# Pieces of the Pool split paced by DVE, and two contexts transposed by DMA, in a decoder layer

### Which function is being tuned?

```python
q = (text_hidden @ Wq).reshape(B, T_text, N_HEADS, HEAD_DIM).transpose(0, 2, 1, 3)     # B=8, T_text=56, 16 heads
k = (vision_tokens @ Wk).reshape(B, T_vis, N_KV_HEADS, HEAD_DIM).transpose(0, 2, 1, 3) # T_vis=1500, width 128
...
scores = jnp.einsum('bhtd,bhsd->bhts', q, k) / scale
mask = vision_mask[:, None, None, :]
scores = jnp.where(mask, scores, -jnp.inf)
attn = jax.nn.softmax(scores, axis=-1)
...
out = jnp.einsum('bhts,bhsd->bhtd', attn, v)
...
return out @ Wo
```

### Which lines change?

Pool's work inside the loop (contexts 3 to 7) is cut in three pieces of four blocks, a cast and a subtraction each, and piece u of context b waits for DVE's low half number 7(b-2)+u+1. The spreading of a mask waits for a low half as well, instead of for the last tile that used the buffer. Contexts 0 to 2 are still split ahead of the loop, now in pieces that follow each other at once. The halves of contexts 0 and 1 are transposed by the sync queue's DMA ahead of the loop, four transposes of 128 x 1536 f16; PE's transposes of them and the copies of ACT and DVE are gone. The PSUM banks of the fills ahead of the loop keep their places.

```diff
@@ FRONT
          ("aoT", 2, "a"), ("WvT", 2, "a"), ("proj", 4, "v"), ("W2", 4, "b"), ("x1T", 2, "b"),
-         ("cT", NB, "av"), ("W2", 4, "b"), ("Qt", 6, "b")]
+         ("W2", 4, "b"), ("Qt", 6, "b")]
@@ context_at_step
     c, j = n // QT + 1, n % QT
-    if c == 1:
-        at = {4: (0, 6), 5: (1, 7), 6: (2, 6)}
-    elif c % 2:
+    if c % 2:
         at = {2: (0, 7), 3: (1, 7), 6: (2, 6)}
     else:
         at = {4: (0, 6), 5: (1, 6), 6: (2, 6)}
-    return (c, *at[j]) if c < B and j in at else None
+    return (c, *at[j]) if 2 <= c < B and j in at else None
@@ sync engine
             def load_context(b, part):
                 if b >= 1:
-                    sp.wait_ge(ctx_split, b)
+                    sp.wait_ge(ctx_split, NB * (b - 1) + part + 1)
...
+            def transpose_whole(b):
+
+                sp.wait_ge(ctx_split, NB * (b + 1))
+                for hl in range(2):
+                    sp.dma_start_transpose(cT[:, b, hl, :].rearrange("p (k t) -> p k t", t=P),
+                                           c16[:, b, hl].rearrange("p k d -> p (k d)")).then_inc(cT_dma[b], 16)
+
             for part in range(3):
                 load_context(1, part)
+            transpose_whole(0)
             load_mask(1)
             for part in range(3):
                 load_context(2, part)
+            transpose_whole(1)
             load_mask(2)
             for part in range(3):
                 load_context(3, part)
@@ gpsimd
+            def split_blocks(b, u):
+
+                blocks = slice(TB * u, TB * (u + 1))
+                nc.gpsimd.tensor_copy(c16[:, b % 4, 0, blocks], c_in[:, blocks]).then_inc(ctx_high, 1)
+                pool.wait_ge(ctx_high, NB * b + u + 1)
+                nc.gpsimd.tensor_tensor(c16[:, b % 4, 1, blocks], c_in[:, blocks], c16[:, b % 4, 0, blocks],
+                                        ALU.subtract).then_inc(ctx_split, 1)
+
             def split_context(b):
+
+                pool.wait_ge(ctx_dma, 64 * (b + 1))
+                for u in range(NB):
+                    split_blocks(b, u)
+
+            def split_in_loop(b):
+
                 pool.wait_ge(ctx_dma, 64 * (b + 1))
                 if b >= 4:
                     pool.wait_ge(pv_done, 2 * b - 6)
-                nc.gpsimd.tensor_copy(c16[:, b % 4, 0], c_in).then_inc(ctx_high, 1)
-                pool.wait_ge(ctx_high, b + 1)
-                nc.gpsimd.tensor_tensor(c16[:, b % 4, 1], c_in, c16[:, b % 4, 0], ALU.subtract).then_inc(ctx_split, 1)
+                for u in range(NB):
+                    pool.wait_ge(p_low, QT * (b - 2) + u + 1)
+                    split_blocks(b, u)
 
             def spread_mask(b):
 
                 pool.wait_ge(mask_dma, 16 * (b + 1))
                 if b >= 2:
-                    pool.wait_ge(masked, QT * (b - 1))
+                    pool.wait_ge(p_low, QT * (b - 1) + 4)
...
-            split_context(3)
+            split_in_loop(3)
             for b in range(2, B):
                 spread_mask(b)
                 if b + 2 < B:
-                    split_context(b + 2)
+                    split_in_loop(b + 2)
@@ tensor engine, ahead of the loop
-            pe.wait_ge(ctx_split, 1)
...
-            for u in range(NB):
-                transpose_context(fill("cT", u).bitcast(F16), 0, u).then_inc(filled, 1)
             for i in LATE_W2:
                 multiply_W2(i)
@@ score
-                if j == 0 and b >= 1:
-                    pe.wait_ge(cT_copied, NB * b)
+                if j == 0 and b < 2:
+                    pe.wait_ge(cT_dma[b], 32)
+                if j == 0 and b >= 2:
+                    pe.wait_ge(cT_copied, NB * (b - 1))
@@ scalar engine, ahead of the loop
-            for u in mine("cT"):
-                copy_cT(0, u, take("cT", u).bitcast(F16)).then_inc(emptied_a, 1)
@@ vector engine, ahead of the loop
-            for u in mine("cT"):
-                nc.vector.tensor_copy(cT[:, 0, :, P * TB * u:P * TB * (u + 1)],
-                                      take("cT", u).bitcast(F16).rearrange("p (s k) -> p s k", s=2)).then_inc(emptied_v, 1)
```

More of the change, by code:

```diff
@@ L79, with __init__ @@
 LATE_HEADS = QH - FIRST_HEADS
+LAST_FILLS = 10
 class Fills:
-    def __init__(self, plan):
+    def __init__(self, plan, ahead, skipped):
         self.where, self.by = {}, []
@@ L89, in __init__, with earlier @@
             self.by += [engines[i % len(engines)] for i in range(n)]
+        self.bank = [(f + skipped * (f >= len(self.by) - ahead)) % 8 for f in range(len(self.by))]
+    def earlier(self, f):
+        same = [g for g in range(f) if self.bank[g] == self.bank[f]]
+        return same[-1] if same else None
     def at(self, name, i=0):
@@ L326, in decoder_kernel @@
         dT_dma = [sem(f"dT_dma{k}") for k in range(2)]
+        cT_dma = [sem(f"cT_dma{k}") for k in range(2)]
         cT_trans, cT_copied = sem("cT_trans"), sem("cT_copied")
@@ L359, in decoder_kernel @@
         y_added, shift_set, out_act = sem("y_added"), sem("shift_set"), sem("out_act")
-        front = Fills(FRONT)
+        front = Fills(FRONT, LAST_FILLS, NB)
         def front_wait(eng, name, i=0):
@@ L593, in fill @@
                 f = front.at(name, i)
-                if f >= 8:
-                    g = f - 8
+                g = front.earlier(f)
+                if g is not None:
                     if front.takes("v", g):
@@ L599, in fill @@
                         pe.wait_ge(emptied_a, front.emptied("a", g))
-                return ps[:, f % 8, :]
+                return ps[:, front.bank[f], :]
             for i in range(4):
@@ L808, in next_context @@
                 if u == 0:
[L809 to L818, removed]
+                    pe.wait_ge(ctx_split, NB * (c + 1))
+                    pe.wait_ge(oT_low, 2 * (c - 2) + 1 if bank == 6 else 2 * (c - 3) + 2)
+                elif u == 2 and c % 2:
                     pe.wait_ge(pair_sum, c - 2)
                 else:
-                    pe.wait_ge(cT_copied, NB * (c - 1) + u)
+                    pe.wait_ge(cT_copied, NB * (c - 2) + u)
                 transpose_context(ps[:, bank].bitcast(F16), c, u).then_inc(cT_trans, 1)
@@ L831, in weigh @@
                         pe.wait_ge(oT_low, g - 1)
-                    if g % 2 == 0 and g // 2 + 1 < B:
-                        pe.wait_ge(cT_copied, NB * (g // 2 + 1))
+                    if g >= 2 and g % 2 == 0 and g // 2 + 1 < B:
+                        pe.wait_ge(cT_copied, NB * (g // 2))
                     if g % 4 == 3 and g // 2 + 2 < B:
-                        pe.wait_ge(cT_copied, NB * (g // 2 + 1) + 2)
+                        pe.wait_ge(cT_copied, NB * (g // 2) + 2)
                     if g >= 4 and g % 4 < 2:
@@ L859, in project @@
                     last.then_inc(proj_done, 1)
-            for u in range(NB):
-                front_wait(pe, "cT", u)
             for n in range(TILES):
@@ L1248, in _ @@
                     c, u, bank = context_at_step(n)
-                    act.wait_ge(cT_trans, NB * (c - 1) + u + 1)
+                    act.wait_ge(cT_trans, NB * (c - 2) + u + 1)
                     copy_cT(c, u, ps[:, bank].bitcast(F16)).then_inc(cT_copied, 1)
```

### Where does the old version spend its time?

How to read it: one execution, slowest core, us unless ns; L and a number is a source line. 1 busy time by engine, 2 the same in 40 slices (tenths; PEclk the granted TensorE clock), 3 DMA queues, 4 the chain that set the end, 5 groups by cost and what they waited for, 6 DMA issues and landing times.

```text
span 448.2 us, 7664 instructions
## 1 busy us (share of the span) xinstructions
PE 420.6 (94%) x2812; PEld 244.4 (55%) x2812; DVE 350.8 (78%) x673; ACT 280.4 (63%) x378; POOL 63.5 (14%) x60
## 2 busy tenths in 40 slices
PE   7999999599999998998999999999988999999992
PEld 5698644245455454454555456555875555555551
DVE  4598669999999879899999998879679555555444
ACT  4547749969968659868859888758533333333333
POOL 4152510600060050050050010000300000000000
PEclk9999999989999999999999999999999999999997
DMA  8952327899999999999999999989999999999301
GB/s 265 371 134 57 86 70 134 157 182 198 220 197 186 179 174 198 221 190 185 213 198 202 161 202 191 198 142 198 194 282 209 253 229 273 256 247 251 69 0 42
DMA packets 234765, 83.03 MB, mean 185 GB/s; under 512 B 194472, under 2 KB 234216, under 8 KB 234472
## 3 DMA queue, kind: packets, MB, share of 16 engines
q1 hardware_dynamic: 234490, 82.31, 91.1%
q10 hardware_dynamic: 238, 0.23, 0.1%
HBM read 33.83 MB, written 0.46 MB: 77 GB/s over the span
## 4 chain that ended last, share of the span: by engine, by line
PE 59%; DVE 21%; DMA 8%; SPq 6%; issue 2%; ACT 2%; DVEq 0%; ACTq 0%
PE ps L844 10%; DVE ra L1524 9%; DVE ra L1499 7%; DMA ra<-ra 7%; PE ps L1059 6%; PE ps L1086 5%; PE ps L1017 5%; PE ps L801 3%; PE ps L803 3%; PE ps L802 3%; PE ps L894 3%; PE ps L1070 3%; PE ps L856 3%; SPq L425 2%; PE ps L771 2%
## 5 line engine op out<-in xcount | busy, mean ns | idle before, releaser
L1524 DVE SCALAR_TENSOR_TENSOR ra<-ra,rr 128x1500 f16<-128x1500 f32 x56 | 109.8, 1961 | 8.2 <-DMA ra<-ra 7.7
L844 PE MATMUL ps<-ra,c 128*128 128x448 f16 x504 | 103.2, 352 | 3.7 <-DVE oT L1532 2.7
L1218 ACT ACTIVATE ra<-ra,nm 128x1500 f32<-128x1500 f32 x56 | 86.5, 1545 | 27.5 <-DVE nm L1499 27.5
L1499 DVE CUSTOM_DVE_ANT_0 ra<-ps,rb 128x1500 f32<-128x1500 f32 x56 | 96.3, 1720 | 6.5 <-PE ps L803 4.7
L1227 ACT ACTIVATE ra<-ra,rr 128x1500 f16<-128x1500 f32 x56 | 86.0, 1536 | 16.6 <-issue 16.6
L844 PEld LDWEIGHTS ps<-ra,c 128*128 128x128 f16 x504 | 48.3, 98 | 48.4 <-issue 5.2
L801 PE MATMUL ps<-rb,rc 128*128 128x500 f16 x168 | 63.7, 379 | 4.9 <-ACT rb L1196 4.9
L803 PE MATMUL ps<-rb,rc 128*128 128x500 f16 x168 | 63.5, 378 | 0.0
L802 PE MATMUL ps<-rb,rc 128*128 128x500 f16 x168 | 63.3, 377 | 0.0
L1314 ACT ACTIVATE rb<-ps 128x96 f32<-128x96 f32 x32 | 8.0, 250 | 51.7 <-PE ps L1059 51.7
L529 POOL CAST c<-rb 128x1536 f16<-128x1536 f32 x8 | 11.7, 1464 | 140.2 <-DMA rb<-in_ctx 130.3
(11 more groups left out here) (212 smaller groups left out, 565.2 us busy)
## 6 DMA issues: line engine op xcount, KB each, us to landing
ra<-in_L_ffn_w_gate SPq DMA_DIRECT2D x6, 768.0 KB, 5.6
ra<-in_L_ffn_w_up SPq DMA_DIRECT2D x6, 768.0 KB, 8.8
ra<-in_L_ffn_w_down SPq DMA_DIRECT2D x6, 768.0 KB, 10.6
rb<-in_ctx SPq DMA_DIRECT2D x16, 256.0 KB
ra<-in_L_xattn_Wq SPq DMA_DIRECT2D x1, 2048.0 KB, 10.0
ra<-in_L_xattn_Wo SPq DMA_DIRECT2D x1, 2048.0 KB, 17.9
ra<-ra SPq DMA_TRANSPOSE x124, 4.3
rb<-in_ctx SPq DMA_DIRECT2D x8, 192.0 KB
```

Source lines behind the costliest of these rows:

```text
L844: last = nc.tensor.matmul(o, c16[:, (g // 2) % 4, ch, t, :], PT[:, ph, t, cols], start=(t == 0 and ch == 0 and ph == 0), stop=(t == KT - 1 ...
L1218: nc.scalar.activation(sc[:, n % 3, :], sc[:, n % 3, :], ACT.Exp, bias=nm[:, n % 3:n % 3 + 1], scale=-1.0, accum_out=rs[:, n % 3:n % 3 + 1 ...
L1499: nc.vector.tensor_tensor_reduce(out=sc[:, n % 3, :].rearrange("p (k s) -> p k s", s=KB), in0=ps[:, NB * (n % 2):NB * (n % 2 + 1), 0:KB], ...
L1524: nc.vector.scalar_tensor_tensor(PL[:, m % 2, 0:SK], sc[:, m % 3, :], rr[:, m % 3:m % 3 + 1], PH[:, m % 2, 0:SK], ALU.mult, ALU.subtract). ...
```

### How long did it take before?

| | |
|---|---|
| measured time | 448.86 us, median of 3 (447.99 to 452.42) |
| profiled execution | 449.92 us, span 448.2 us, mean granted PE clock 0.991 |
| busy | PE 420.6, DVE 350.8, ACT 280.4, POOL 63.5 us |
| L1524, low half of p | x56, 109.8 us, mean 1961 ns |
| L1499, mask and extreme | x56, 96.3 us, mean 1720 ns |
| DMA queue 1, share of 16 engines | 91.1% |
| first score matmul, last of the loop's weighing | 55.06 us, about 310 us |

### What was predicted before the run?

The prediction took the cross-attention loop as bound by DVE up to about 91 us and by PE late, the lead changing hands between. Terms 3.5 + 2 + 1.3, about 7 us, gave 442.0 us, range 437.5 to 446.5.

### Faster or slower?

Faster: a run takes 0.72% less time than it did.

The changed kernel takes 447.32 us (median of 13 runs, 444.44 to 448.28) against 449.62 us of the kernel before beside it (13 runs, 447.99 to 452.45); the ratio is 0.9928, with a 95% interval of 0.9910 to 0.9947. By that ratio it is 3.2 us (the two medians differ by 2.3), where about 7 were forecast, and 447.32 us lies above the stated range, which ended at 446.5. The profiled executions have spans of 445.1 and 448.2 us, so the two traces show 3.1 us.

The account below looks back on a forecast made before the run.

Parts of the forecast that it names:

- DVE and Pool do not share the stretch of a low half, and a paced third of a split fits beside the mask instruction: In the loop: a third, about 0.5 us cast and 1.04 subtraction, 1.6 with semaphore, fits beside DVE's 1.72 us L1499.
- Each time it meets a subtraction: In the loop, DVE's low half of p costs 4.3 to 4.4 us instead of 1.79 whenever it meets a Pool subtraction.
- the collisions counted, three low halves and 7.6 us: Three long low halves on the chain give back about 2.5 us each, 7.6 of DVE.
- 3.5 us come back between 116 and 250 us, since PE has 7.6 us of gaps there: Loop, 116 to 250 us: PE is nearly full, with 7.6 us of gaps, so only 3.5 us is counted back.
- The first tiles give 2 us, from Pool's split and mask and from ACT's three copies: First tiles, bound by DVE: Pool's split and mask and ACT's three copies of the second context leave, 2 us.
- PE loses 1.3 us of transposes ahead of the loop: Ahead of the loop: PE loses three groups of transposes at 0.45 us, 1.3 us in all; its matmuls follow closely.
- The added transposes fall where DMA is little used: Ahead of the loop: the four added DMA transposes fall where DMA is little used, and their data is early.
- The forecast's way to the slow side, a queue held up by Pool's later pieces: Sync queue, waiting for Pool pieces, delays p's transposes five times about 1.5 us: 456 us; slower by over 1%, 0.04.

### Why the forecast of 7 us was wrong: the later stalls' gain went to the transposes

**The main cause.** The loop runs over 56 tiles of query rows; tile times are the starts of DVE's mask instruction. The change took all collisions of Pool with DVE out of the loop (56 low halves of p at 1778 ns instead of 1961, 10.2 us of DVE), and the 48 tiles from tile 7 to tile 55 became only 0.66 us shorter, because where DVE ran ahead it met a full queue: the one that transposes p by DMA. The shortest step of DVE from tile to tile is 3.73 us, and two transposes, 1.85 us each when they follow each other, are 3.7. DVE's wait for them grew from 7.7 to 16.5 us as its own work shrank, and PE's gaps between 90 and 310 us stayed (7.7 us before, 8.5 after). The queue is full in stretches only: the mean step from tile 7 to tile 55 is 4.5 us, and the queue itself waited for other engines 26 us of these 218 before and 32 of 217 after. With the low half's transposes cut to a twelfth, and PE's work kept the same, the changed kernel took 439.23 instead of 447.32 us, and there the pacing was worth 7.3 us against whole, unpaced splits (446.49 us), 4.7 of them behind tile 7. With full transposes the pacing was worth 2.3 us by the medians (447.32 against 449.59 us; 3.1 by the ratios to the kernel before), and 1.3 behind tile 7. The Trainium skill, *DMA: Bandwidth & Descriptors*, section "DMA Transpose (X-bar)", has these transposes reorder data by a crossbar on the write side of the DMA; no run here tells the crossbar from the DMA engines or from the queue that issues them.

Point by point:

- *DVE and Pool do not share the stretch of a low half, and a paced third of a split fits beside the mask instruction.* Right in the main. Before, the low half that began at 125.77 us took 4.31 us beside a subtraction of 3.11 us from 125.40 on; after, none of 56 is over 1.782 us. The mask instruction stayed at 1720 ns with Pool beside it. "Each time it meets a subtraction" was too much: the low half at 79.51 us began ahead of the subtraction and took 1.77 us, and there the subtraction took 4.60 us instead of 3.10. And the collisions counted, three low halves and 7.6 us (7.7 by their own rows), were not all: another took 3.19 us, one beside the spreading of a mask 2.98, and the low halves gave back 10.2 us together. The Trainium skill, *SBUF — State Buffer*, "Who interferes with whom", has DVE and GpSimd share one pair of ports under an exclusive lock, and a DVE instruction with two SBUF inputs contend with a GpSimd one that reads SBUF. The traces agree: the low half reads two SBUF operands and was held up, the mask instruction reads PSUM and one SBUF operand and was not, and even a product of two 128x1 operands took 1.10 us instead of 0.16 beside Pool's cast. A third of the split costs 0.61 us for the cast and 1.16 for the subtraction, not 0.5 and 1.04.
- *3.5 us come back between 116 and 250 us, since PE has 7.6 us of gaps there.* **This step failed.** The lead between tile 7 and tile 55 grew by 0.66 us. The forecast took PE's gaps for a result of the stalls and did not look at what ended them. Between 90 and 310 us, 2.4 of the 7.7 us of gaps ended with ACT's copy of the next context. The larger of these close a chain with neither Pool nor a low half that is held up: transposes in the queue, ACT's high half that waits for a buffer, ACT's copy behind it, PE's scores. It was in the trace before (176 to 183 us, 240 to 248 us), and after the change the gaps that end with the copy are 4.6 us. Of the others, two do go back to long low halves through DVE's low half of the attention output: 0.85 us at 136 us, 1.82 us at 202 us. The second is gone after the change; the first is still 0.84 us at 132 us, where DVE had waited 1.3 us for a transpose instead. So 2.7 us of the gaps hung on the stalls in the trace before, and new waits for transposes and copies took their place.
- *The first tiles give 2 us, from Pool's split and mask and from ACT's three copies.* The size was near, 2.67 us. What the forecast summed is a product, however: with the DMA transposes alone the first seven tiles gave 0.01 us, with the pacing alone 0.21, with both 2.67. Without the collisions, DVE was 1.46 us ahead at tile 6, and then PE waited 2.96 us for the third copy of the second context and ran tile 7's scores 0.42 us apart instead of 0.21, at a granted clock of 0.52; without the copies, the collisions (0.94 us of a cast, 0.5 of a subtraction, 1.2 of a mask) set the pace.
- *PE loses 1.3 us of transposes ahead of the loop.* Right but for 0.3 us. From PE's first transposes of the key weights to DVE's first mask it is 47.52 us in both kernels that transpose by PE, 46.49 in the changed one, 46.5 to 46.7 in the three others that transpose the contexts by DMA: 0.8 to 1.0 us. The arrival of those weights itself moves between 9.6 and 10.5 us from one execution to another, as much as this term: at tile 0 the changed kernel leads by 1.11 us, and the one with its low transposes cut to a twelfth, the same up to there, by 0.08.
- *The added transposes fall where DMA is little used.* Right: the changed kernel's waits name none of them, and the queue's transposes of p begin well behind the last of them (issued at 50.51 us), at 67.91 us against 69.02 before.
- **Nothing was set down for the end of the loop**, and 1.3 us of the lead are lost there: from the last tile's mask to the end of the span it is 139.5 us before, 140.8 after, and about 139 in both kernels whose low transposes are cut to a twelfth. The last low half's transpose took 5.99 us from its issue at 316.07, against 3.85 before. That full transposes cost this 1.8 us of the changed kernel is shown by those two kernels; why the last one took longer is open. A faster DVE is not shown to be the reason: with the first two contexts transposed by DMA and nothing else, tile 55 starts within 0.1 us of the kernel before, and the end takes 140.5 us.
- *The forecast's way to the slow side, a queue held up by Pool's later pieces,* occurred once and not five times: one wait of 0.9 us for a piece of a split, at 140 us on the chain of waits. It is no large part of what is missing.

The sum as the two traces have it: 1.11 us ahead of the loop, 2.67 in the first seven tiles, 0.66 behind them, less 1.33 at the end, 3.1 us.

### What carries over to other kernels?

A stall that is removed is worth what the next limit leaves. Before a gap of PE is credited to a stall, follow that gap back in the chain of waits: if it ends at a queue that issues without a pause in that stretch, the faster engine will only wait for that queue. And where two things hold the same stretch (here collisions on DVE, and a copy on ACT that PE waits for), taking away one shows next to nothing; the pair must be priced as a pair.

### What was not expected of the hardware?

A 128 x 1536 f16 transpose takes the queue 1.8 to 1.9 us to issue when others went right before it (99 to 105 us of the changed kernel), and about 1.4 us when none did (1.45 at 67.91 us), so two for a tile are 3.7 us of DVE's shortest step of 3.73 us behind tile 7. And a gap of PE can cost more than its length: with Pool's pacing alone, PE stood idle for 2.96 us before tile 7, and the nine score matmuls behind it (87.05 to 90.6 us) came 0.42 us apart, against 0.21 at the full granted clock. The granted clock of 87.05 to 90.30 us was 0.52, the lower of PE's two levels, 1.2 GHz; over 72 to 91 us it was 0.91. That is about 1.9 us on top of the gap. In the changed kernel, with PE's gaps there 3.3 us in all, it was 1.00. The Trainium skill, *TensorE: Matmul & The Clock Gate*, Part 1, lists two states of the clock gate, 1.2 GHz idle and 2.4 GHz busy; the spacings agree, one being twice the other.
